# The dense stage's row moments: seven small operations from GpSimd to VectorE, and the power one unit sooner

**Profiler page.** One profiled execution on the slowest core, in us unless ns is written; L12 is line 12 of the kernel. 1 busy time (PEld: TensorE's weight loads), 2 busy tenths in 40 slices (PEclk: granted clock), 3 DMA queues, 4 the chain that ended last, 5 costly groups with the idle time before them and its releaser, 6 DMA issues. The chain is left out here.

```text
span 2452.4 us, 37109 instructions
## 1 busy us (share of the span) xinstructions
PE 2135.8 (87%) x7934; PEld 1316.1 (54%) x7934; DVE 1835.3 (75%) x3214; ACT 1491.0 (61%) x2703; POOL 1626.7 (66%) x1478
## 2 busy tenths in 40 slices
PE   5998999999999999999666666499979997988886
PEld 3565556656656656656433343356655665555554
DVE  5776777777777777777468788689978996766664
ACT  5876787888888888888456666545543443222222
POOL 3345676676676676674488888388848773666664
PEclk9999999999999999999867766699999998999988
DMA  4446555545545545545334445222212222112221
GB/s 121 131 148 124 117 129 143 137 127 148 142 126 148 145 126 146 146 126 152 95 104 129 135 130 135 79 51 58 59 44 53 59 59 53 40 47 50 55 52 39
DMA packets 263792, 251.79 MB, mean 103 GB/s; under 512 B 67112, under 2 KB 203329, under 8 KB 263738
## 3 DMA queue, kind: packets, MB, share of 16 engines
q1 hardware_dynamic: 203490, 206.22, 29.7%
q0 software_dynamic: 59200, 44.60, 8.3%
q10 hardware_dynamic: 1048, 0.40, 0.1%
HBM read 84.79 MB, written 166.80 MB: 103 GB/s over the span
## 5 line engine op out<-in xcount | busy, mean ns | idle before, releaser
L740 POOL TENSOR_TENSOR arena<-arena 128x500 f32<-128x500 f32 x300 | 374.2, 1252 | 320.6 <-ACT arena L1245 274.3
L1460 PE MATMUL bank<-arena 128*128 128x500 f32 x1200 | 544.4, 589 | 6.5 <-DVE arena L968 6.5
L812 POOL DMA_INDIRECT work<-h_rows,h_idx x300 | 401.0, 1337 | 102.2 <-issue 86.4
L1460 PEld LDWEIGHTS bank<-arena 128*128 128x128 f32 x1200 | 213.4, 191 | 194.7 <-issue 164.8
L953 DVE SCALAR_TENSOR_TENSOR bank<-bank,bias_h,arena 128x500 f32<-128x500 f32 x300 | 222.1, 740 | 92.2 <-PE bank L1460 39.4
L1608 PE MATMUL bank<-work,Wet 128*128 128x500 f32 x600 | 268.9, 591 | 7.6 <-DVE work L1106 7.6
L968 DVE TENSOR_TENSOR arena<-arena,bank 128x500 f32<-128x500 f32 x300 | 202.4, 675 | 67.5 <-POOL arena L740 59.5
L1240 ACT ACTIVATE arena<-bank,bias_g 128x500 f32<-128x500 f32 x300 | 204.4, 681 | 76.9 <-PE bank L1466 64.4
L1455 PEld LDWEIGHTS bank<-ident,arena 128*125 128x125 f32 x1200 | 175.9, 188 | 131.0 <-issue 86.0
L1245 ACT ACTIVATE arena<-bank,bias_g 128x500 f32<-128x500 f32 x300 | 204.7, 682 | 63.1 <-DVE bank L964 31.2
L1359 ACT ACTIVATE step_parts<-arena 128x500 fp32r (+1 forms) x75 | 46.5, 620 | 301.2 <-PE bank L1645 299.0
(11 more groups left out here) (198 smaller groups left out, 4919.7 us busy)
## 6 DMA issues: line engine op xcount, KB each, us to landing
h_rows<-arena SPq DMA_DIRECT2D x100, 448.0 KB
h_rows<-arena SPq DMA_DIRECT2D x200, 224.0 KB
arena<-in_x SPq DMA_DIRECT2D x100, 224.0 KB
out<-arena SPq DMA_DIRECT2D x100, 224.0 KB
h_rows<-work SPq DMA_DIRECT2D x75, 224.0 KB
work<-slot_type SPq DMA_DIRECT2D x25, 250.0 KB, 4.2
work<-slot_dst SPq DMA_DIRECT2D x24, 250.5 KB, 3.5
h_rows<-zero_rows SPq DMA_DIRECT2D x25, 224.0 KB
```

The lines of the kernel that those rows point to most:

```text
L740: p.tensor_tensor(Keep[:, l % 2, :], Zg[:, l % 2, :], Fd[:, par * LANES + l, :] if s == 0 else Hd[:, l, :], ALU.mult).then_inc(d_keep, 1)
L812: p.indirect_dma_start(HG[:, b, j * D:(j + 1) * D], None, h_rows[t], bass.IndirectOffsetOnAxis(ap=(h_idx if t else h0_idx)[:, k:k + 1], ax ...
L1460: return m.matmul(out_bank, Whh[:, k, :], Hd[:, l, :], start=True, stop=True)
```

**Starting point.**

| what | before |
|---|---|
| median of 3 runs | 2444.37 us (2443.26 to 2444.52) |
| the profiled execution's own time | 2454.32 us |
| its span | 2452.4 us |
| TensorE busy (PE) | 2135.8 us, 87% |
| VectorE busy (DVE) | 1835.3 us, 75% |
| ScalarE busy (ACT) | 1491.0 us, 61% |
| GpSimd busy (POOL) | 1626.7 us, 66% |
| HBM traffic | 103 GB/s over the span |

**Reference program.**

```python
def _layernorm(x, axis=-1, eps=1e-05):
    m = jnp.mean(x, axis=axis, keepdims=True)
    v = jnp.var(x, axis=axis, keepdims=True)
    return (x - m) / jnp.sqrt(v + eps)

# x: (50000, 128) float32; 12500 edges, sorted by dst
h = jnp.maximum(_layernorm(x), 0.0)
x = x + attention_over_edges(h, src, dst)        # 4 heads
h = jnp.maximum(_layernorm(x), 0.0)
features = h
for _ in range(3):                               # STEPS
    t = jnp.einsum('nd,kod->kno', h, W_et) + b_et[:, None, :]
    a = jax.ops.segment_sum(t[etypes, src], dst, num_segments=n_nodes)
    gi, gh = a @ W_ih.T + b_ih, h @ W_hh.T + b_hh
    ir, iz, in_ = jnp.split(gi, 3, axis=1)
    hr, hz, hn = jnp.split(gh, 3, axis=1)
    r, z = sigmoid(ir + hr), sigmoid(iz + hz)
    n = tanh(in_ + r * hn)
    h = (1 - z) * n + z * h
gate = sigmoid(concatenate([h, features], axis=1) @ i_w.T + i_b)
x = x + gate * (h @ j_w.T + j_b)
```

**Patch.** VectorE makes the variance (plus eps) and the negated mean of group g+1 in `dense_var`, directly behind its last statistics of unit 5. GpSimd keeps two operations, the power and the shift; it issues them behind its product of unit 5 instead of that of unit 6. Where GpSimd squared half the difference of the two partial means, VectorE multiplies by 0.25 and by both factors in one operation. Two constant tiles and their memsets go.

```diff
--- before.py
+++ after.py
@@ -198,8 +198,6 @@
         shift = sb("shift", [P, LANES, J])
         rstd = sb("rstd", [P, LANES, J])
         mom = sb("mom", [P, 4, LANES * J])
-        halves = sb("halves", [P, LANES * J])
-        inv_d = sb("inv_d", [P, LANES * J])
         eps = sb("eps", [P, LANES * J])
         minus_half = sb("minus_half", [P, LANES * J])
 
@@ -298,6 +296,8 @@
         d_x_in = [sem(f"d_x_in{l}") for l in range(LANES)]
         d_stat = sem("d_stat")
         mom_done = sem("mom_done")
+        mom_powered = sem("mom_powered")
+        d_var = sem("d_var")
         d_rstd = sem("d_rstd")
         d_normed = sem("d_normed")
         d_x_turned = sem("d_x_turned")
@@ -482,7 +482,7 @@
             for table, edges in ((s_src, src), (s_dst, dst), (s_type, etype)):
                 sp.dma_start(blocks_of(flat(table)), blocks_of(edges)).then_inc(edges_copied, 16)
 
-            sp.wait_ge(iota_done, 7)
+            sp.wait_ge(iota_done, 5)
             sp.dma_start(first_slot.rearrange("(p c) o -> p (c o)", p=P), zero_i[:]).then_inc(zero_stored, 16)
 
             def store_pairs(g, par, l):
@@ -594,42 +594,20 @@
             nc.gpsimd.iota(slot_iota[:], pattern=[[P, NB]], base=0, channel_multiplier=1).then_inc(iota_done, 1)
             p = nc.gpsimd
             p.memset(zero_i[:], 0).then_inc(iota_done, 1)
-            p.memset(halves[:], 0.5).then_inc(iota_done, 1)
-            p.memset(inv_d[:], 1.0 / D).then_inc(iota_done, 1)
             p.memset(eps[:], EPS).then_inc(iota_done, 1)
             p.memset(minus_half[:], -0.5).then_inc(iota_done, 1)
             p.memset(zero_rows[:], 0.0).then_inc(iota_done, 1)
-            pool.wait_ge(iota_done, 7)
-
-            def moments(st, shift_out, rstd_out, n, before):
-
-
-                c = [mom[:, i, 0:n] for i in range(4)]
-                p.tensor_tensor(c[0], st[:, :, 1], st[:, :, 4], ALU.add)
-                p.tensor_tensor(c[1], st[:, :, 1], st[:, :, 4], ALU.subtract)
-                p.tensor_tensor(c[2], st[:, :, 2], st[:, :, 5], ALU.add).then_inc(mom_done, 1)
-                pool.wait_ge(mom_done, before + 1)
-                p.tensor_tensor(c[0], c[0], minus_half[:, 0:n], ALU.mult)
-                p.tensor_tensor(c[1], c[1], halves[:, 0:n], ALU.mult)
-                p.tensor_tensor(c[2], c[2], inv_d[:, 0:n], ALU.mult).then_inc(mom_done, 1)
-                pool.wait_ge(mom_done, before + 2)
-                p.tensor_tensor(c[1], c[1], c[1], ALU.mult)
-                p.tensor_tensor(c[2], c[2], eps[:, 0:n], ALU.add).then_inc(mom_done, 1)
-                pool.wait_ge(mom_done, before + 3)
-                p.tensor_tensor(c[3], c[1], c[2], ALU.add).then_inc(mom_done, 1)
-                pool.wait_ge(mom_done, before + 4)
-                p.tensor_tensor(rstd_out, c[3], minus_half[:, 0:n], ALU.pow).then_inc(mom_done, 1)
-                pool.wait_ge(mom_done, before + 5)
-                return p.tensor_tensor(shift_out, c[0], rstd_out, ALU.mult)
+            pool.wait_ge(iota_done, 5)
 
             def dense_rstd(g):
 
-                pool.wait_ge(d_stat, (g + 1) * LANES)
+                flat_lanes = lambda ap: ap.rearrange("p l j -> p (l j)")
+                pool.wait_ge(d_var, g + 1)
                 need(pool, d_normed, g * LANES)
-                flat_lanes = lambda ap: ap.rearrange("p l j -> p (l j)")
-                moments(stats[:, :, :, :].rearrange("p l j s -> p (l j) s"), flat_lanes(shift[:, :, :]),
-                        flat_lanes(rstd[:, :, :]), LANES * J, g * 5).then_inc(d_rstd, 1)
-
+                p.tensor_tensor(flat_lanes(rstd[:, :, :]), mom[:, 3, :], minus_half[:], ALU.pow).then_inc(mom_powered, 1)
+                pool.wait_ge(mom_powered, g + 1)
+                p.tensor_tensor(flat_lanes(shift[:, :, :]), mom[:, 0, :], flat_lanes(rstd[:, :, :]),
+                                ALU.mult).then_inc(d_rstd, 1)
 
             def sort_edges():
 
@@ -739,7 +717,7 @@
                     pool.wait_ge(d_z, unit(g, s, l))
                     p.tensor_tensor(Keep[:, l % 2, :], Zg[:, l % 2, :],
                                     Fd[:, par * LANES + l, :] if s == 0 else Hd[:, l, :], ALU.mult).then_inc(d_keep, 1)
-                    if q == STATS_AT + LANES and not last:
+                    if q == STATS_AT + LANES - 1 and not last:
                         dense_rstd(g + 1)
                     if table:
                         table(k, q)
@@ -873,8 +851,25 @@
                     ins = v.bn_stats(stats[:, l, j, :], X[:, j, :])
                 ins.then_inc(d_stat, 1)
 
+            def dense_var(g):
+
+                c = [mom[:, i, :] for i in range(4)]
+                st = stats[:, :, :, :].rearrange("p l j s -> p (l j) s")
+                dve.wait_ge(d_stat, (g + 1) * LANES)
+                need(dve, d_rstd, g)
+                v.tensor_tensor(c[0], st[:, :, 1], st[:, :, 4], ALU.add)
+                v.tensor_tensor(c[1], st[:, :, 1], st[:, :, 4], ALU.subtract)
+                v.tensor_tensor(c[2], st[:, :, 2], st[:, :, 5], ALU.add).then_inc(mom_done, 1)
+                dve.wait_ge(mom_done, g * 2 + 1)
+                v.tensor_scalar(c[0], c[0], -0.5, None, ALU.mult)
+                v.scalar_tensor_tensor(out=c[1], in0=c[1], scalar=0.25, in1=c[1], op0=ALU.mult, op1=ALU.mult)
+                v.tensor_scalar(c[2], c[2], 1.0 / D, EPS, ALU.mult, ALU.add).then_inc(mom_done, 1)
+                dve.wait_ge(mom_done, g * 2 + 2)
+                v.tensor_tensor(c[3], c[1], c[2], ALU.add).then_inc(d_var, 1)
+
             for l in range(LANES):
                 dense_stats(0, 0, l)
+            dense_var(0)
             dve.wait_ge(weights_in, 16 * n_weights)
             chain(v.tensor_tensor(bias_g[:, :], bias_i[:, :], bias_h[:, :], ALU.add))
 
@@ -906,7 +901,7 @@
                 v.tensor_scalar(dst_pair_idx[:], edge_cols[:, 1, :], float(E // 2), None, ALU.add)
                 v.scalar_tensor_tensor(out=put_idx[:], in0=edge_cols[:, 2, :], scalar=float(SKIP), in1=edge_cols[:, 1, :],
                                        op0=ALU.mult, op1=ALU.add)
-                dve.wait_ge(iota_done, 7)
+                dve.wait_ge(iota_done, 5)
                 v.tensor_scalar(slot1[:], slot_iota[:], 1.0, None, ALU.add)
                 v.tensor_scalar(plain_row[:, 0, :], edge_cols[:, 0, :], 2.0, float(E + 2), ALU.mult, ALU.add)
                 v.tensor_scalar(plain_row[:, 1, :], edge_cols[:, 0, :], float(E + 1), None, ALU.add).then_inc(idx_ready, 1)
@@ -921,6 +916,8 @@
                             residual(g - 1, 1 - par, LANES - 1)
                         if STATS_AT <= s * LANES + l < STATS_AT + LANES and not last:
                             dense_stats(g + 1, 1 - par, s * LANES + l - STATS_AT)
+                        if s * LANES + l == STATS_AT + LANES - 1 and not last:
+                            dense_var(g + 1)
                 finish_unit(g, par, STEPS - 1, LANES - 1)
                 for l in range(LANES):
                     b = l % 2
```

**Forecast.** The prediction took TensorE as the dense stage's limit, with at most 0.8 us a group to win. 0.3 us won 24 times, 7 us, plus 0.5 us for the first group: 2444.4 minus 7.5 is 2437 us, between 2427 and 2447.

**Outcome.** Change in run time: +0.92%.

| what | before | after |
|---|---|---|
| median | 2444.11 us (2443.26 to 2444.52, 4 runs) | 2464.38 us (2463.55 to 2469.97, 4 runs) |
| ratio to before | 1 | 1.0092, 95% interval 1.0078 to 1.0107 |
| span of the profiled execution | 2452.4 us | 2468.2 us |
| VectorE busy | 1835.3 us | 1862.4 us |
| GpSimd busy | 1626.7 us | 1571.9 us |

The kernel became 20.3 us slower. The lines of the change moved up a little: L968 of before is L965 after, L740 is L718, L1207 is L1204, L953 is L950, L1240 is L1237.

What follows compares the result with a forecast made beforehand.

Steps and rivals of the forecast that it cites:

- the sum: Dense stage: 0.3 us a group won, 24 times, 7 us, plus perhaps 0.5 us from the first group's shorter chain.
- the 7 us of its own term: Dense stage: 0.3 us won 24 times, of the 0.8 us a group that TensorE could win at most.
- Its strongest way to slower: Moments: VectorE's seven operations cost 1.5 us, unit 6's product ends after 588; 0.3 us lost a group, 2451 us; slower 0.10.
- the 0.9 estimated: VectorE behind the last statistics: seven added operations with two waits take 0.9 us, 1.5 us at most.
- its wait for the shift: ScalarE's first normalisation: loses its wait, 1.03 us in the group shown; the shift is ready near 586.3 instead of 589.3.
- VectorE's wait for the product: VectorE's state update waits 59.5 us for GpSimd's Keep product; unit 7's product was to end near 588.8 instead of 590.5.
- half a microsecond a group as a wait for unit 6's product: ScalarE gets back about half of its lost 1.03 us wait, as unit 6's product ends near 587.5.
- GpSimd's small operations: Moments: the change takes eight small operations from GpSimd and puts seven on VectorE.
- The product of unit 7: GpSimd: follows unit 6's product directly and ends near 588.8 instead of 590.5, with the last statistics ending at 582.19.
- TensorE's idle time in a group: Dense stage: at most 0.8 us a group can be won; 0.3 us of it was counted as won.

Runs made afterwards that it cites:

- 184 to 479: The changed kernel as built, named by the instruction numbers of VectorE's loop of two groups; 2464.38 us.
- 185 to 458: The kernel before with 16 already satisfied waits ahead of VectorE's loop, named by the loop's instruction numbers; 2471.88 us, ratio 1.0093.
- 189 to 462: The kernel before with 20 already satisfied waits ahead of VectorE's loop, named by the loop's instruction numbers; 2484.57 us, ratio 1.0148.

**Why the prediction was wrong.**

The forecast was 2437 us and faster; measured were 2464.38 against 2444.11 us, slower by 0.92%.

**The main cause.** VectorE's loop of two groups grew by 22 instructions and moved by 15, and its code was fetched again at each of the ten jumps back. The changed kernel with nothing but 60 idle instructions ahead of that loop took 2443.94 us instead of 2464.38, ratio to before 1.0007 (0.9997 to 1.0018), and the packets of the instruction queue fell from 88 back to 38, as before. The other way round, 16 idle instructions ahead of the loop of the old kernel, with no part of the change in it, made that one 0.93% slower (0.69% to 1.17%) and raised its packets from 38 to 88. 20.4 us over ten jumps is 2.0 us a jump; the trace has nearly the same in another form, 48.29 us for an odd group and 46.07 for an even one. In the loop's first operation VectorE stood still for 2.83 us, although ScalarE's gate, which the profile names as releaser, was done 3.0 us before it started and the gate product 2.3 us before. VectorE's sequencer had taken no instruction at all for 3.8 us, from the branch at 857.19 to 861.01; in the kernel before this gap is 0.29 us.

The Trainium skill, on the page "Runtime: NRT & Kernel Launch", in the section on instruction fetch mechanics, says that most engines keep 32 KiB of code in two blocks of 16 KiB, 256 instructions each, and that a taken branch to a target outside the two loaded blocks has to fetch it before execution goes on. The runs agree that such a jump waits for its code: only loops that touch three such stretches were slow, each jump back of those added 5 packets of about 8 KB (50 packets over ten jumps), and the loss was about 2 us a jump with the changed kernel. In the size of a block the trace differs, and it decides: the packets came one at a time, the last three when VectorE stood near its instructions 200, 329 and 457, so about 128 instructions apart and not 256. The same section calls the crossing of a block in straight code mostly hidden; that no run here was made to measure.

**The step that failed: the sum.** It counted only what was done and who waits for whom: 0.3 us a group won. It had no term for where code stands, which cost 20.4 us, and the 7 us of its own term were not there either, as the next paragraph shows. Its strongest way to slower was that VectorE's seven operations would cost 1.5 us. They took 0.95 us, from 922.92 to 923.87 in one group, near the 0.9 estimated. The 2451 us of that rival came from the wrong mechanism.

**The mechanisms around the moments: right in kind, too hopeful in size.** I expected ScalarE to lose its wait for the shift; it did, from 21.4 us to 0. I expected VectorE's wait for the product to shrink; it halved, from 59.5 to 30.2 us. I expected ScalarE to get back half a microsecond a group as a wait for unit 6's product. In the group read it got back 0.98 us of idle time in front of unit 8's update gate. Of GpSimd's small operations nine moved and not eight, which no term of the sum used. The product of unit 7 was to end 6.6 us after the last statistics; it ended 6.8 us after them. With the code's place taken out, by the 60 idle instructions, the rearrangement came to plus 0.07% with an interval from minus 0.03% to plus 0.18%: nothing, and not the minus 7 us of the sum. In the later half of the dense stage, two groups (the mean of the last four spans between VectorE's loop branches) took 92.1 us in that kernel and 92.0 us in the kernel before: TensorE's idle time in a group, which was to shrink by 0.3 us, is 0.88 to 0.89 us there against 0.87 to 0.88 before.

**Which half of the change eats the gain.** GpSimd was put one unit sooner, and in the group read it stood still for 3.17 us until the variance arrived, with unit 6's product behind it. With the loop moved and the power put back behind unit 6's product the kernel took 2434.08 us, 0.28% under before (0.15% to 0.41%), 9.9 us under the same kernel with the power one unit sooner. So with the code's place out of the way, seven operations on VectorE for nine on GpSimd are worth 7 to 8 us, and issuing GpSimd's rest one unit sooner costs about that or a little more. Nearly all of it arises in the first half: the first six spans of two groups took 563.7 us with the power back behind unit 6, 575.1 us with it one unit sooner and 574.9 us in the kernel before, while the last four were 92.0 to 92.1 us each in all three.

**What stays open.** That q14 carries VectorE's code was not shown by name; but its packets rise and fall with the place of VectorE's loop, and they come at the same places of that loop at each jump. Whether code is held in stretches of 256 instructions or in four pieces of 128 with one fetched ahead was not separated by a run; both fit all times, the packets fit the second. That the first edge falls at 193 and not at 256 would be explained by some 63 instructions that run ahead of the program; that is an estimate from 256 - 193, and was not tested. And the 9.9 us of the earlier unit are measured, but their way is only partly seen: from group 1 to group 12 the traces of the two kernels with the moved loop differ by 10.3 us (first reset gates from 81.8 to 609.5 us against 80.7 to 598.1), from group 12 to 24 by 1.8 us (to 1163.4 against 1150.2). In the first half VectorE also waits for the loads of x; how the late product and those loads work together was not separated.

**What to carry to other kernels.**

Before an engine's loop gets more instructions, count them: with start and end of the body, not its length alone. Here 273 instructions were slow at one place and 295 were not at another, and the cure was to move the loop. A loss that appears in every second group, once per jump back, while the group between is unchanged, points at code and not at the work; and the number of packets on the instruction queue confirms it in one row.

When part of a serial chain is moved to another engine, leave the remainder behind work that is ready. An in-order engine that waits for the new producer delays everything queued behind it.

**What the runs showed of the hardware that was not expected.**

- Idle instructions can make a kernel faster: 60 instructions of waits already met took 20.4 us off 2464.38 us. And they can make it slower: 20 of them added 38.9 us to 2445.68 us.
- The price of a jump back is not one number. By the medians, ten of them cost 20.3 us with the loop at 184 to 479, 26.2 us at 185 to 458 and 38.9 us at 189 to 462. In the last four spans of two groups it is 2.3 us for the first two (94.4 against 92.1 us, 94.3 against 92.0) and 4.2 us for the third (96.2); in the first six it is 2.1, 3.1 and 5.1 us, and some packets of the code took up to 3.55 us there instead of 0.31. Each is against the same kernel with its loop at a place that costs nothing. Why the first two differ in the first six spans was not separated.
- The second fetch is covered only if enough work was issued ahead of the edge. With the loop at 184 VectorE's sequencer stops there too, from 861.56 to 863.46, but three operations already issued run until 863.23; at 189 a second stop of 1.47 us is in the trace.
- The profile shows such a stop as a wait for whichever instruction came last. The sign is a releaser that had ended long before, here 3.0 us.
- On VectorE the small operations of 125x16 took 0.17 to 0.19 us each and followed one another at 0.09 to 0.10 us, about 0.20 us where a wait lay between; GpSimd's power on the same shape took 2.94 us.
